# Narrow attentions: the maxima of two heads on two row tiles, four PSUM banks for maxima and two for scores

## What was changed

The maxima of two heads are made by two matmuls that use rows 0 to 63 and rows 64 to 127 of the array. Each contracts 64 rows in place of 72; by a new order of the stack the eight rows left out are the products of the two lowest parts. For the odd heads, rows 0 to 63 are copied into tiles at partitions 64 to 127 by two more DMAs a half. Chunks come in pairs, two pairs a step, after the second and the fourth score. The maxima get four PSUM banks in place of three and the scores two in place of three. The ramp of a2 is 8 chunks a step in place of 7.

```diff
-    R = 4
-    BANKS = 3
+    R, RO = 4, 3
+    MAX_BANKS, BANKS = 4, 2
...
-    chunks = [(h, j, qq, c) for h, (u, Q) in enumerate(halves) for qq in range(4) for j in range(HG)
-              for c in range(2) if not causal or c * W < (4 * Q + qq + 1) * P]
+    chunks = [(h, j, qq, c) for h, (u, Q) in enumerate(halves) for qq in range(4) for pair in (0, 2)
+              for c in range(2) if not causal or c * W < (4 * Q + qq + 1) * P for j in (pair, pair + 1)]
...
-    ramp = 16 if causal else 7
+    ramp = 16 if causal else 8
...
+            odd_qs = [m.sb(f"odd_qs{r}", [P, NQ, 2, W], BF16) for r in range(RO)]
+            odd_ks = [m.sb(f"odd_ks{r}", [P, 2, S], BF16) for r in range(RO)]
...
-            m_ps = m.ps("m_ps", [P, BANKS, W])
+            m_ps = m.ps("m_ps", [P, MAX_BANKS, W])
...
+            def copy_odd(engine, u):
+                r, o = u % R, u % RO
+                if u >= RO:
+                    engine.wait_ge(max_full, chunks_to[NQ * (u - RO) + NQ - 1])
+                for Q in range(NQ):
+                    engine.wait_ge(stacks_in[Q][r], (48 if Q else 64) * (u // R + 1))
+                    if Q == 0:
+                        engine.dma_start(odd_ks[o][P // 2:P, :, :],
+                                         ks[r][0:P // 2, 1::2, :]).then_inc(odd_in[Q][o], 16)
+                    engine.dma_start(odd_qs[o][P // 2:P, Q, :, :],
+                                     qs[r][0:P // 2, Q, 1::2, :]).then_inc(odd_in[Q][o], 16)
...
-                    def maximum(i):
+                    def maxima(i):
...
+                        stacks = ((qs[u % R][0:P // 2, Q, j, q_at], ks[u % R][0:P // 2, j, c * W:c * W + end]),
+                                  (odd_qs[u % RO][P // 2:P, Q, j // 2, q_at],
+                                   odd_ks[u % RO][P // 2:P, j // 2, c * W:c * W + end]))
+                        if i + 1 >= MAX_BANKS:
+                            pe.wait_ge(max_taken, i + 2 - MAX_BANKS)
+                        for n, (queries, keys) in enumerate(stacks):
+                            mm = nc.tensor.matmul(m_ps[:, (i + n) % MAX_BANKS, 0:end], queries, keys,
+                                                  start=True, stop=not diagonal)
...
+                    pe.wait_ge(odd_in[0][0], 32)
...
-                        now = range(chunks_until(t - 1), chunks_until(t))
+                        now = range(chunks_until(t - 1), chunks_until(t), 2)
...
                         for j in range(HG):
                             if t + 1 < NSTEPS:
                                 scores(t + 1, j)
                             for i in now[j * len(now) // HG:(j + 1) * len(now) // HG]:
-                                maximum(i)
+                                maxima(i)
```

More of the change, by code:

```diff
@@ L157, in narrow_attention @@
     q_dram = nc.dram_tensor(f"{name}_q_parts", [B, NQ, 3, G * DH, HG, W], BF16, kind="Internal").ap()
-    k_dram = nc.dram_tensor(f"{name}_k_parts", [B, G * DH, 3, HG, S], BF16, kind="Internal").ap()
+    k_dram = nc.dram_tensor(f"{name}_k_parts", [B, G, 3, DH, HG, S], BF16, kind="Internal").ap()
     in_unit = [(Q, k) for Q in range(NQ) for k in range(4 * Q + 4 if causal else TB)]
@@ L222, in narrow_attention @@
             stacks_in = [[m.sem(f"stacks_in{Q}_{r}") for r in range(R)] for Q in range(NQ)]
+            odd_in = [[m.sem(f"odd_in{Q}_{r}") for r in range(RO)] for Q in range(NQ)]
             max_full = m.sem("max_full")
@@ L253, in store @@
                         for c in range(3):
-                            sp.dma_start(k_dram[b, :, c, :, :], parts[:, 2 * b + 1, c, :]).then_inc(stored, 16)
+                            sp.dma_start(k_dram[b, :, c].rearrange("g d j n -> g (d j) n"),
+                                         parts[:, 2 * b + 1, c, :]).then_inc(stored, 16)
                         sp.wait_ge(stored, 80 * (b + 1))
                     def load_unit(u):
-                        r, b, rows = u % R, u % B, slice(u // B * DH, (u // B + 1) * DH)
+                        r, b, g = u % R, u % B, u // B
                         if u >= R:
                             sp.wait_ge(scores_full, (u - R + 1) * NS * HG)
-                        src = k_dram[b, rows].rearrange("d c j n -> (d c) (j n)")
+                        src = k_dram[b, g].rearrange("c d j n -> (c d) (j n)")
                         sp.dma_start(ks[r][0:ROWS, :, :].rearrange("p h n -> p (h n)"),
@@ L265, in load_unit @@
                             for a in range(3):
-                                src = q_dram[b, Q, a, rows].rearrange("d j n -> d (j n)")
+                                src = q_dram[b, Q, a, g * DH:(g + 1) * DH].rearrange("d j n -> d (j n)")
                                 sp.dma_start(qs[r][3 * DH * a:3 * DH * (a + 1), Q, :, :].rearrange("p h n -> p (h n)"),
-                                             src[:, None, :].to_broadcast([DH, 3, HG * W])
+                                             src[None, :, :].to_broadcast([3, DH, HG * W])
                                              ).then_inc(stacks_in[Q][r], 16)
@@ L282, in _ @@
                     load_shift(0)
+                    copy_odd(sp, 1)
                     load_unit(2)
                     load_unit(3)
+                    copy_odd(sp, 2)
                     for t in range(NSTEPS):
@@ L291, in _ @@
                             load_unit(u + R - 1)
+                        if (Q, k) == in_unit[NS // 2] and u + R - 1 < U:
+                            copy_odd(sp, u + R - 1)
                 @block.gpsimd
@@ L349, in project_v @@
                     def project_v(g):
-                        if g >= BANKS:
-                            pe.wait_ge(v_moved, g - BANKS + 1)
+                        if g >= MAX_BANKS:
+                            pe.wait_ge(v_moved, g - MAX_BANKS + 1)
                         for c in range(4):
                             t = 4 * g + c
-                            mm = nc.tensor.matmul(m_ps[:, g % BANKS, c * P:(c + 1) * P], xT[:, t * P:(t + 1) * P],
+                            mm = nc.tensor.matmul(m_ps[:, g % MAX_BANKS, c * P:(c + 1) * P], xT[:, t * P:(t + 1) * P],
@@ L355, in project_v @@
                                                   w_sb[:, 2, :], start=True, stop=True)
                         mm.then_inc(v_made, 1)
-                    def maximum(i):
+                    def maxima(i):
                         h, j, qq, c = chunks[i]
                         u, Q = halves[h]
[L361 to L367, removed]
+                        q_at, end = slice(qq * P, (qq + 1) * P), width(Q, qq, c)
+                        diagonal = causal and c * W <= (4 * Q + qq) * P < (c + 1) * W
+                        stacks = ((qs[u % R][0:P // 2, Q, j, q_at], ks[u % R][0:P // 2, j, c * W:c * W + end]),
[6 more added lines that the diff above has]
+                                                  start=True, stop=not diagonal)
+                            if not diagonal:
+                                mm.then_inc(max_full, 1)
@@ L368, in maximum @@
                         if diagonal:
-                            mm = nc.tensor.matmul(m_ps[:, i % BANKS, end - P:end], mask[:, 0, :], mask[:, 1, :],
-                                                  start=False, stop=True)
-                        mm.then_inc(max_full, 1)
+                            for n in range(2):
+                                nc.tensor.matmul(m_ps[:, (i + n) % MAX_BANKS, end - P:end], mask[:, 0, :], mask[:, 1, :],
+                                                 start=False, stop=True).then_inc(max_full, 1)
@@ L427, in _ @@
                     pe.wait_ge(stacks_in[0][0], 64)
-                    for i in range(chunks_until(-1)):
-                        maximum(i)
+                    pe.wait_ge(odd_in[0][0], 32)
+                    for i in range(0, chunks_until(-1), 2):
+                        maxima(i)
                     turn_max(0)
@@ L439, in _ @@
                                 pe.wait_ge(stacks_in[Q][u % R], (48 if Q else 64) * (u // R + 1))
+                                pe.wait_ge(odd_in[Q][u % RO], (16 if Q else 32) * (u // RO + 1))
                         for j in range(HG):
@@ L478, in _ @@
                         cast_mid(2 * b + 1)
+                    copy_odd(act, 0)
                     for t, (u, Q, k) in enumerate(steps):
@@ L510, in move_v @@
                         nc.vector.tensor_tensor(v_tok[:, 4 * g:4 * g + 4, :],
-                                                m_ps[:, g % BANKS, :].rearrange("p (t n) -> p t n", n=P),
+                                                m_ps[:, g % MAX_BANKS, :].rearrange("p (t n) -> p t n", n=P),
                                                 b_row[:, 0:1, :].to_broadcast([P, 4, P]), ALU.add).then_inc(v_moved, 1)
@@ L518, in maximum @@
                         nc.vector.tensor_reduce(part_max[:, h % 2, c, 4 * j + qq:4 * j + qq + 1],
-                                                m_ps[:, i % BANKS, 0:width(Q, qq, c)], AX_X, ALU.max,
```

(1 more changed line is left out.)

## What the kernel has to compute

```python
q = x @ Wq + bq                                   # then split into 16 heads of 8
dots = jnp.einsum('bhid,bhjd->bhij', q, k) * scale
dots = jnp.where(causal_mask, mask_value, dots)   # a0 only
attn = jax.nn.softmax(dots, axis=-1)              # fp32, subtracts the row maximum
out = jnp.einsum('bhij,bhjd->bhid', attn, v)
```

## Baseline

| | before |
|---|---|
| median of 3 | 3938.77 us (3935.26 to 3943.11) |
| profiled execution, its own time | 3947.22 us |
| span in the trace | 3945.4 us |
| PE, DVE, ACT busy over the span | 3289.7, 2419.8, 1802.9 us |
| PE matmuls of the maxima, a2 (L366) | x512, 201.8 us busy, mean 398 ns |
| DVE reductions of the maxima, a2 (L518) | x512, 318.3 us busy, mean 682 ns |
| ACT exponentials, a2 (L487) | x512, 265.6 us busy, mean 603 ns |

### Profiler output for the unedited kernel

How to read it: one execution, slowest core, us unless ns; L and a number is a source line. 1 busy time by engine, 2 the same in 40 slices (tenths; PEclk the granted TensorE clock), 3 DMA queues, 4 the chain that set the end, 5 groups by cost and what they waited for, 6 DMA issues and landing times. The chain is left out here.

```text
span 3945.4 us, 61576 instructions
## 1 busy us (share of the span) xinstructions
PE 3289.7 (83%) x22625; PEld 1590.3 (40%) x22625; DVE 2419.8 (61%) x4382; ACT 1802.9 (46%) x3345; POOL 392.5 (10%) x551
## 2 busy tenths in 40 slices
PE   5997808969999437574599999999899899999997
PEld 2443204532332326453244444444455444444443
DVE  5775983258886643252466666667433476777776
ACT  2664600025777103232366656656222366666664
POOL 1111600020000243403100000000000000000000
PEclk7998955878999769787699999999899799999998
DMA  3001000011000339405100000000000000000000
GB/s 98 26 26 45 1 0 0 1 54 46 25 14 1 122 102 255 122 38 157 45 12 12 12 12 7 12 12 7 17 16 11 28 12 12 12 12 12 12 12 14
DMA packets 119053, 141.21 MB, mean 36 GB/s; under 512 B 17576, under 2 KB 102584, under 8 KB 116920
## 3 DMA queue, kind: packets, MB, share of 16 engines
q1 hardware_dynamic: 98832, 112.11, 9.4%
q10 hardware_dynamic: 13824, 12.64, 1.1%
q0 software_dynamic: 6144, 12.86, 1.1%
HBM read 82.63 MB, written 37.75 MB: 31 GB/s over the span
## 5 line engine op out<-in xcount | busy, mean ns | idle before, releaser
L903 DVE TENSOR_REDUCE a_neg_max<-a_s_ps 128x1 f32<-128x1024 f32 x512 | 626.8, 1224 | 199.8 <-PE a_s_ps L765 199.5
L765 PE MATMUL a_s_ps<-a_keys,a_q_own 64*128 64x512 f32 x1024 | 561.4, 629 | 41.3 <-issue 30.8
L871 ACT ACTIVATE a_probs<-a_s_ps,a_neg_max 128x1024 f32<-128x1024 f32 x512 | 572.9, 1119 | 13.0 <-DVE a_neg_max L903 12.9
L835 PE MATMUL a_o_ps<-a_probsT,a_values 128*64 128x512 f32 x2048 | 569.4, 620 | 0.0
L913 DVE COPY a_probsT<-a_t_ps 128x512 f32<-128x512 f32 x512 | 353.8, 691 | 339.9 <-PE a_t_ps L848 339.5
L765 PE MATMUL a_s_ps<-a_keys,a_q_swap 64*128 64x512 f32 x1024 | 561.5, 629 | 0.0
L882 ACT COPY a_probsT<-a_t_ps 128x512 f32<-128x512 f32 x512 | 299.5, 585 | 499.4 <-PE a_t_ps L848 492.6
L848 PEld LDWEIGHTS a_t_ps<-all_ident,a_probs 64*128 64x128 f32 x8192 | 296.2, 139 | 421.8 <-issue 416.6
L848 PE MATMUL a_t_ps<-all_ident,a_probs 64*128 64x64 f32 x8192 | 365.9, 229 | 0.4 <-DVE a_probsT L913 0.3
L518 DVE TENSOR_REDUCE a2m_part_max<-a2m_m_ps 128x1 f32<-128x512 f32 x512 | 318.3, 682 | 50.9 <-PE a2m_m_ps L366 47.0
L487 ACT ACTIVATE a2m_probs<-a2m_s_ps 128x512 f32<-128x512 f32 x512 | 265.6, 603 | 132.2 <-PE a2m_s_ps L391 132.0
(11 more groups left out here) (428 smaller groups left out, 4602.2 us busy)
## 6 DMA issues: line engine op xcount, KB each, us to landing
a_q_swap<-a_q_own SPq DMA_DIRECT2D x64, 256.0 KB
f3q_slots<-f3qt_zeros SPq DMA_DIRECT2D x12, 816.0 KB, 11.8
f3ql_block_rows<-f3q_slots SPq DMA_DIRECT2D x36, 272.0 KB
f3ql_w<-in_f_qkv_w ACTq DMA_DIRECT2D x72, 128.5 KB
f3ql_w<-in_f_qkv_w SPq DMA_DIRECT2D x72, 128.5 KB
f3q_results<-f3ql_result SPq DMA_DIRECT2D x36, 256.0 KB, 3.7
a0m_ks<-a_k_parts SPq DMA_DIRECT2D x8, 576.0 KB
a0m_qs<-a_q_parts SPq DMA_DIRECT2D x48, 96.0 KB
```

The source lines that it names most:

```text
L765: mm = nc.tensor.matmul(s_ps[:, n % 2, half * W:(half + 1) * W], q[half], keys[b][half * DH:(half + 1) * DH, 0 if shared_keys else e, :], ...
L835: mm = nc.tensor.matmul(o_ps[half * DH:(half + 1) * DH, :], values[vb][:, kt, 0:DH] if shared_keys else values[vb][:, kt, e * DH:(e + 1) * ...
L871: nc.scalar.activation(probs[:, n % 4, :], s_ps[:, n % 2, :], ACT.Exp, bias=neg_max[:, n % 4:n % 4 + 1], accum_out=den[:, at % 4, n % 4:n ...
L903: nc.vector.tensor_reduce(neg_max[:, n % 4:n % 4 + 1], s_ps[:, n % 2, :], AX_X, ALU.max, negate=True).then_inc(max_ready, 1)
```

## On the chip

New time over old: 1.0303, so slower.

The changed kernel takes 4054.68 us (median of 4, 4050.68 to 4072.43) against 3937.98 us: 1.0303 times as long, 95% interval 1.0270 to 1.0337. It is 117 us slower, where 56 us were forecast. The profiled execution took 4058.43 us, with a span of 4056.6 us.

The account below looks back on a forecast made before the run. PE set the pace before; with two score banks a ring through ACT and PE would. Losses of 34 and 6 us in a2, 12 in a0, some 2 per attention start: about 56 us slower, 3995 us, range 3952 to 4028.

Parts of the forecast that it names:

- the late start: Start of each attention: copies for the odd heads stand before the first maxima, some 2 us in each, an estimate.
- the price of a pair between scores and sums: Steps of a2: from the fourth score past one chunk or pair to the sums, 0.53 us for either.
- The ring of two score banks: Steps of a2: fourth score waits for second exponential; 3.15 us against 2.85, losing 0.30 us in each of 112 steps.
- the forecast 40 us in a2: Loss in a2: 34 us over 112 steps, and 6 us over the last 12, which have no chunks.
- the 12 us for a0: Causal attention: estimated loss of 12 us; half its 96 steps are full width, narrow ones have shorter rings, masks hide part.
- A pair in the place of one chunk: Steps of a2: the way from fourth score to sums takes 0.53 us past a chunk or a pair alike.
- The copies' own term: Start of each attention: copies for the odd heads cost some 2 us, an estimate.

## Looking back

### Why the prediction was right in direction and too small

The two maxima of a pair did run side by side, and the forecast direction was right; 3995 us were forecast, with 3952 to 4028 as the range, and 4054.68 measured, 117 us lost in place of 56. Two terms of the sum were too small: the late start, and the price of a pair between scores and sums.

**The main causes of the loss.** It has three pieces of like size, read in the time of the two attentions, which lost 129 us. Four banks for the maxima and two for the scores, put alone into the kernel before, cost 49 us in the two attentions; that kernel takes 3984.35 us, 1.0105 times the kernel before. The new order of the stack came with a new layout of the key parts in DRAM, the part ahead of the eight dims within each group of four heads, so that a key store writes four blocks, one a group. It cost 43 us: with the old layout put back the changed kernel takes 4008.16 us, 46.5 less. The third piece, 36 us, is what is left: the pairs with their copies and the other ramp, from the changed kernel with the old layout against the banks alone. The sizes of the first and the third go by this order. Pairs and copies put in first, with three banks for the maxima, three for the scores and the old layout, lose 69 us in the attentions, and four and two banks then only 17 more: either split of the six banks makes one of the two wait. The stages outside the attentions gave 18 us back in the profiled execution.

**The ring of two score banks: right.** The forecast was that with two banks the fourth score of a step would wait for the second exponential, that the chunk, the sums and the next step's first score, which stand behind it in PE's queue, would wait with it, and that a step of a2 would so take 3.15 us against 2.85. With the banks alone changed a step takes 3.10 us, the forecast 40 us in a2 were 37, and the 12 us for a0, an estimate without a sum behind it, were 12, in part by luck.

**A pair in the place of one chunk: failed, in size.** The forecast took the way from the fourth score past a pair to the sums to be as long as past one chunk, 0.53 us. In a2 it is 0.64 us past a pair: 0.32 from score to pair, where a plain chunk follows a score by 0.22, and 0.32 more to the sums. That 0.11 us is the difference between 3.21 and 3.10 us a step. The Trainium skill, "TensorEngine Tiling (Array Packing)", section "Key Properties", says that changing the tiling mode drains the engine; the trace agrees, with 0.1 us more where a matmul of 75 rows is followed by one of 64. In a0 two masks of 128 rows follow each diagonal pair, where one follows a chunk. A full-width diagonal step with the banks alone, from the fourth score to the sums, and then one of the changed kernel:

```profile
227.54 0.38 PE L391 MATMUL a0m_s_ps<-a0m_qs,a0m_ks 75*128 75x512 bf16 x1
...
227.81 0.38 PE L366 MATMUL a0m_m_ps<-a0m_ks,a0m_qs 72*128 72x512 bf16 x1
...
228.18 0.43 PE L408 MATMUL a0m_o_ps<-a0m_probs,a0m_vb 128*32 128x128 f32 x8
```

The same view of the changed kernel, in a0:

```profile
256.04 0.39 PE L420 MATMUL a0m_s_ps<-a0m_qs,a0m_ks 75*128 75x512 bf16 x1
...
256.42 0.28 PE L393 MATMUL a0m_m_ps<-a0m_ks,a0m_qs 64*128 64x256 bf16 x1
...
256.85 1.07 PE L437 MATMUL a0m_o_ps<-a0m_probs,a0m_vb 128*32 128x512 f32 x8
```

It is 0.64 us past a chunk of 512 keys and its mask, and 0.81 us past a pair of 256 keys and its two masks. From the first sums to the last, pairs and copies cost 18 us in a0 and 11 in a2.

**The start: failed, in cause and size.** The forecast put some 2 us on each attention for the copies of the odd heads. The first sums came 25 us late in a0 and 18 us late in a2. It was not the copies in the main: with them in place and only the old layout put back, a0 starts as before and a2 is 5.5 us late. (With three and three banks besides, 3.1 and 10.0 us late.) The copies' own term was too small all the same: with the old layout put back the first chunk still starts 6.6 us later than before in a0 and 5.1 in a2, which a shorter wait behind it hid in a0. The step that failed was to give the new layout of the key parts in DRAM no term at all: the three key stores of a batch took 12.5 and 24.0 us to the next load in place of 4.6 and 11.4, and load, first maxima and first scores hang on them one behind the other. With the stores as one unbroken block each and the order of rows kept, the first three took 4.6 us again, at a DMA share of 0.91 in place of 0.37. That brought back 28 us of the 38 that the old layout saves at the two starts. The Trainium skill, "DMA: Bandwidth & Descriptors", section "Rules for kernel authors", says that an outermost dimension of fewer than 16 confines a transfer to at most that many of the 16 DMA engines. The changed store had four groups outermost, and the trace agrees: with only these stores on the way the share was 0.25, four of 16. What the rest of the layout's price is made of stays open. The queries' loads are a candidate, with three copies outermost in place of eight dims: the share while the first loads ran was 0.14 changed (44.5 to 47.5 us) and 0.41 with the old layout.

**What was not forecast at all.** Stages whose code is the same ran 18 us shorter, 12 of them between the two attentions, where a window of 75 us in the experts' stage shows a granted clock of 0.77 in place of 0.61, a mix of the two levels of 1.2 and 2.4 GHz, at PE busy for 71 and 72 us. What decides the clock there was not tried; the shorter stages hid part of the loss.

**Why three banks each did not save it.** With three PSUM banks for the maxima and three for the scores, and the rest as changed, the kernel takes 4030.67 us. The scores no longer set the step, but the second pair of a step waits for DVE, which has to empty one of the first pair's banks, and a step takes 3.03 us. Four banks for maxima in pairs, three for scores and one each for sums and transposes make nine, one more than any kernel here uses. With the old layout of the keys as well it still takes 3988.08 us, since its step is longer than the 2.85 us of single chunks.

### What to carry to other kernels

When a buffer moves from one queue of work to another, follow the queue that lost it round its ring: what waits for the buffer, what stands behind it in the same engine's order, and what that releases. Count the dimension that a transfer meets first, on both sides, whenever a layout is changed "only in order": the same bytes in the same rows took 12.5 us in place of 4.6. And before matmuls are paired on row tiles, count the changes of shape between them and the banks that a pair holds; half of PE's time for the maxima was given back here and bought nothing.

### What the runs showed of the hardware

- A pair of 64 rows starts 0.32 us after a score of 75 rows, a chunk of 72 rows 0.22 us after it. From a pair back to a score it was 0.32 us too (three and three banks). All stream 512 columns at the granted clock 1.00. A chunk's weights were loaded 0.21 us before its matmul began, a pair's only as it began.
- Four sums matmuls on two column groups take 0.98 us, and eight on four take 1.00: the groups run side by side, so a split by heads doubles the time.
- Three stores of 256 KB in 2 KB rows, with the queries' stores just ahead of them, took 4.6 us to the load behind them with 128 rows as one dimension, or with 32 rows outermost, and 12.5 us with four groups outermost, the DMA share then being 0.25.
- The rest of the kernel, with unchanged code, took from 3144 to 3186 us in eight profiled executions. Between the two compared above, one stage ran at a granted clock of 0.61 and of 0.77. A difference of 0.5% between two kernels is better read in the stretch that was changed than in the total.
